# Scratch of q, k and x laid out for rows of 8 KB, with fewer and wider transfers

### Which function is being tuned?

```python
x = layernorm(x)                                 # over all 2048 channels of a token
y = einsum('blhc,hoc->bloh', x.reshape(b, l, 512, 4), W)     # 3 outputs of 512
y = (y - mean(y)) * rsqrt(var(y) + eps) * gamma + beta
q, k, v = (y_o @ qkv_w[o].T for o in range(3))   # 16 heads of 32
q, k = rope(q, pos), rope(k, pos)
p = softmax(where(mask, q @ k.T / sqrt(32), -1e30))
attn = p @ v
h = rat_write(x, attn, ...)                      # hidden state, needs the normed x again
# then a second read, an MLP of width 2048, a second write, and a product
# with a 2048 x 2048 matrix of signs
```

### What does the change do?

The scratch of q and k is laid out with the rope rows outside and the heads inside, so the two heads of a pair lie side by side, 8 KB for each partition. A pair's operands come in 4 transfers instead of 12; one that fills two stacks with the same data reads its source twice. The scaled x is stored in 4 pieces of 128 partitions for each block, each after its own scaling, instead of 4 groups of 32 partitions after the last one; its partitions are now ordered by c, then h, then j as the scratch has them, and the weights on the host are permuted to fit. The reload of x waits for its own piece to be read instead of the whole block.

```diff
-PARTS = ((0, 0, 1), (0, 1, 0))
+PARTS = (((0, 2 * HD, 0), (2 * HD, STACK, 1)), ((0, HD, 1), (HD, STACK, 0)))
...
-def rows_of_x(t, x_c, c, n):
-    q = P // C
-    return (t["X"][c * q:(c + 1) * q, n % 2], x_c[c][:, :, n * T:(n + 1) * T])
+def scaled_piece(t, xn_s, a, n):
+    return (t["X"][:, n % 2, a * C:(a + 1) * C], xn_s[n, a].rearrange("c h j t -> (c h) j t"))
...
-    i, row = e // (NH // 2), e % (NH // 2) * (HD // 2)
+    i, g = e // (NH // 2), e % (NH // 2)
     for o in range(2):
-        for j, k in enumerate(PARTS[o]):
-            for half in range(2):
-                at = j * HD + half * (HD // 2)
-                yield (tiles[o][at:at + HD // 2],
-                       qk_s[o, k, b, i, half, row:row + HD].rearrange("(e r) t -> r e t", e=2))
+        for first, last, k in PARTS[o]:
+            src = qk_s[o, k, b, i, :, :, g:g + 2].rearrange("half r e t -> (half r) e t")
+            if last - first > HD:
+                src = src.unsqueeze(0).to_broadcast([(last - first) // HD, HD, 2, L])
+            yield (tiles[o][first:last], src)
...
                 for n in range(2, NB):
                     half = n % 2
-                    eng.wait_ge(xn_out[half].sem, xn_out[half].at(n // 2 - 1, C))
-                    eng.wait_ge(rd.sem, rd.at(n - 2, 3 * HC))
+                    eng.wait_ge(xn_out[half].sem, xn_out[half].at(n // 2 - 1, HC))
                     for a in range(HC):
+                        eng.wait_ge(rd.sem, rd.at(n - 2, 2 * HC + a + 1))
                         eng.dma_start(*piece_of_x(t, io["x_read"], a, n)).then_inc(x_in[half].sem, x_in[half].unit)
...
-                        eng.dma_start(io["qk_s"][OUTPUT[s], k, b, u // 2, u % 2, :, h * T:(h + 1) * T], tile[a][:].bitcast(F32)
+                        eng.dma_start(io["qk_s"][OUTPUT[s], k, b, u // 2, u % 2, :, :, h * T:(h + 1) * T].rearrange("r g t -> g r t"), tile[a][:].bitcast(F32)
...
-                        eng.wait_ge(xn.sem, xn.at(n, X_SCALED + HC))
-                        for c in range(C):
-                            src, dst = rows_of_x(t, io["xn_c"], c, n)
+                        for a in range(HC):
+                            eng.wait_ge(xn.sem, xn.at(n, X_SCALED + a + 1))
+                            src, dst = scaled_piece(t, io["xn_s"], a, n)
                             eng.dma_start(dst, src).then_inc(xn_out[n % 2].sem, xn_out[n % 2].unit)
...
-        loaded = [ev(f"loaded{a}", per=12, unit=16) for a in range(2)]
+        loaded = [ev(f"loaded{a}", per=4, unit=16) for a in range(2)]
...
-                        eng.dma_start(pieces(v)[b][:], io["xn"][:, c * HC:(c + 1) * HC, tokens(v)]).then_inc(h_in[b].sem, h_in[b].unit)
+                        eng.dma_start(pieces(v)[b][:], io["xn_s"][v, :, c].rearrange("a h j t -> (h j) a t")).then_inc(h_in[b].sem, h_in[b].unit)
...
-    io["qk_s"] = nc.dram_tensor("qk_scratch", [2, 2, B, 2, 2, P, L], F32, kind="Internal").ap()
+    io["qk_s"] = nc.dram_tensor("qk_scratch", [2, 2, B, 2, 2, HD // 2, NH // 2, L], F32, kind="Internal").ap()
...
-    xn = nc.dram_tensor("xn_scratch", [NF, P, B * L], F32, kind="Internal").ap()
-    io["xn"] = xn.rearrange("f p t -> p f t")
-    io["xn_c"] = [xn[c * HC:(c + 1) * HC].rearrange("a (j h) t -> h (a j) t", j=C) for c in range(C)]
+    io["xn_s"] = nc.dram_tensor("xn_scratch", [NB, HC, C, P // C, C, T], F32, kind="Internal").ap()
```

More of the change, by code:

```diff
@@ L245, in z_place @@
             return 1 if (n, s) == (NB - 1, 1) else 0
-        xn_out = [ev(f"xn_out{a}", per=C, unit=16) for a in range(2)]
+        xn_out = [ev(f"xn_out{a}", per=HC, unit=16) for a in range(2)]
         xm, xv = ev("xm", per=2), ev("xv", per=HC + 1)
@@ L366, in _ @@
                             eng.wait_ge(stored[a].sem, stored[a].at(0, 2 * (unit_of(L // T, 0) // UNITS)))
-                        eng.wait_ge(xn_out[0].sem, xn_out[0].at(NB // 2 - 1, C))
+                        eng.wait_ge(xn_out[0].sem, xn_out[0].at(NB // 2 - 1, HC))
                         eng.wait_ge(rd.sem, rd.at(NB - 2, 3 * HC))
@@ L375, in _ @@
                         load_turns(n)
-                eng.wait_ge(first_in.sem, first_in.at(k=12))
+                eng.wait_ge(first_in.sem, first_in.at(k=4))
                 for half in range(2):
-                    eng.wait_ge(xn_out[half].sem, xn_out[half].at(NB // 2 - 1, C))
+                    eng.wait_ge(xn_out[half].sem, xn_out[half].at(NB // 2 - 1, HC))
             @block.tensor
@@ L1082, in maxima @@
                     if m == 0 and n:
-                        eng.wait_ge(loaded[n % 2].sem, loaded[n % 2].at((n - 1) // 2, 12))
+                        eng.wait_ge(loaded[n % 2].sem, loaded[n % 2].at((n - 1) // 2, 4))
                     ring_free(eng, n, ("max", m))
@@ L2489, in read_by_rows @@
         for h in range(q):
-            e[:, h, :, :, h] = w.reshape(NF, q, o, C)[:, h].transpose(2, 0, 1)
+            e[:, h, :, :, h] = w.reshape(HC, q, C, o, C)[:, h].transpose(3, 0, 1, 2).reshape(C, NF, o)
         return e.reshape(P, NF, o, q)
@@ L2494, in read_gb, with by_quarters @@
         return np.stack([g.reshape(o, HC, P), b.reshape(o, HC, P)]).transpose(3, 0, 1, 2)
+    def by_quarters(w):
+        return w.reshape(P // C, C, *w.shape[1:]).swapaxes(0, 1).reshape(w.shape)
     def small(w):
@@ L2532, in layouts @@
         "x": x.reshape(B * L, HC, P, C).transpose(3, 1, 2, 0).reshape(NF, P, B * L),
-        "x_read": x.reshape(NB, T, HC, C, P // C, C).transpose(0, 2, 5, 4, 3, 1).reshape(NB, HC, P, C * T),
+        "x_read": x.reshape(NB, T, HC, P // C, C, C).transpose(0, 2, 5, 3, 4, 1).reshape(NB, HC, P, C * T),
         "pos": np.broadcast_to(pos_BxS.reshape(GROUPS, 1, TG), (GROUPS, HD // 2, TG)).reshape(P, TG),
@@ L2541, in layouts @@
         "read1": read_by_rows(L0_xattn_attn_read_w, 3),
-        "read1_gb": read_gb(L0_xattn_attn_read_g, L0_xattn_attn_read_b, 3),
+        "read1_gb": by_quarters(read_gb(L0_xattn_attn_read_g, L0_xattn_attn_read_b, 3)),
         "read2": read(L0_xattn_mlp_read_w, 2),
         "read2_gb": read_gb(L0_xattn_mlp_read_g, L0_xattn_mlp_read_b, 2),
-        "qkv": np.concatenate([halves(L0_xattn_qkv_w[:2]), L0_xattn_qkv_w[2:]]).reshape(3, H, HC, P).transpose(3, 0, 2, 1).reshape(P, 3 * HC * H),
+        "qkv": by_quarters(np.concatenate([halves(L0_xattn_qkv_w[:2]), L0_xattn_qkv_w[2:]]).reshape(3, H, HC, P).transpose(3, 0, 2, 1)).reshape(P, 3 * HC * H),
         "wall_a": wall(L0_xattn_attn_wod_w, L0_xattn_attn_wab_w).transpose(1, 0, 2),
```

### What does the profiler show before the change?

The page is one execution under the profiler, slowest core; times in us unless marked ns, Lnnn a source line. Parts: engine busy times, 40 slices in busy tenths (PEclk is TensorE's granted clock), DMA queues, the critical chain, the costliest instruction groups (busy, mean ns, idle before and its releaser), DMA issues.

```text
span 2121.3 us, 25086 instructions
## 1 busy us (share of the span) xinstructions
PE 1901.5 (90%) x9562; PEld 1321.9 (62%) x9562; DVE 1314.1 (62%) x1659; ACT 890.2 (42%) x1191; POOL 345.3 (16%) x300
## 2 busy tenths in 40 slices
PE   4789887899899983699899999999999999989997
PEld 0335445555555552377677777677777777667786
DVE  4566767566566649769468459567459567578110
ACT  4646654477676761361362530262530261432000
POOL 0013433324323500000000001100001100011011
PEclk8889998699999996799999999999999999999999
DMA  7547456999999915357467659577559668669675
GB/s 262 162 110 215 130 150 172 305 293 295 296 287 297 304 40 208 144 194 280 156 255 294 223 174 259 168 288 283 218 171 267 190 252 292 253 163 256 155 184 120
DMA packets 137853, 464.71 MB, mean 219 GB/s; under 512 B 32128, under 2 KB 32768, under 8 KB 120320
## 3 DMA queue, kind: packets, MB, share of 16 engines
q1 hardware_dynamic: 105136, 324.16, 48.3%
q0 software_dynamic: 30432, 128.46, 19.6%
q10 hardware_dynamic: 2160, 10.43, 1.4%
HBM read 323.79 MB, written 139.20 MB: 218 GB/s over the span
## 4 chain that ended last, share of the span: by engine, by line
PE 43%; DVE 10%; ACT 4%; DMA 2%; issue 2%; SPq 0%; POOLq 0%; POOL 0%; DVEq 0%; ACTq 0%
PE ps L1964 15%; PE ps L1770 8%; PE ps L1772 7%; PE ps L1771 7%; DMA up<-up_s_scratch 2%; DVE Y L2290 2%; PE ps L1829 1%; PE ps L1838 1%; ACT L1993 1%; PE ps L1867 1%; DVE hidden L2233 1%; DVE hidden L2239 1%; PE ps L1879 1%; DVE hidden L2236 1%; PE ps L1790 1%
## 5 line engine op out<-in xcount | busy, mean ns | idle before, releaser
L1964 PE MATMUL ps<-XH,sign_half 128*128 128x512 f32 x768 | 305.6, 398 | 4.4 <-DVE product_scaled L2388 4.4
L1964 PE MATMUL ps<-XL,sign_half 128*128 128x512 f32 x768 | 301.0, 392 | 0.0
L1770 PE MATMUL ps<-ZH,up 128*128 128x512 f32 x512 | 204.4, 399 | 14.1 <-DVE ZL L2319 8.9
L1197 ACT ACTIVATE probs<-ps 128x512 f32<-128x512 f32 (+3 forms) x384 | 176.3, 490 | 95.7 <-PE ps L1112 73.9
L1771 PE MATMUL ps<-ZL,up 128*128 128x512 f32 x512 | 200.3, 391 | 0.0
L1772 PE MATMUL ps<-ZH,up 128*128 128x512 f32 x512 | 200.2, 391 | 0.0
L1964 PEld LDWEIGHTS ps<-XH,sign_half 128*128 128x128 f32 x768 | 145.3, 189 | 45.5 <-issue 9.4
L1964 PEld LDWEIGHTS ps<-XL,sign_half 128*128 128x128 f32 x768 | 145.3, 189 | 31.9 <-issue 1.9
L1296 DVE CUSTOM_DVE_ANT_0 masked_scores<-ps,wide_mask 128x128 f32<-128x128 f32 (+3 forms) x256 | 120.7, 486 | 67.2 <-PE ps L1086 66.2
L1127 PE MATMUL ps<-probs,values 128*32 128x512 f32 (+3 forms) x768 | 137.7, 500 | 0.0
L1127 PE MATMUL ps<-probs,ones_sum 128*32 128x512 f32 (+3 forms) x768 | 137.7, 500 | 0.0
(11 more groups left out here) (366 smaller groups left out, 4048.1 us busy)
## 6 DMA issues: line engine op xcount, KB each, us to landing
sign_half<-sign_s_scratch SPq DMA_DIRECT2D x128, 512.0 KB, 5.0
up<-up_s_scratch SPq DMA_DIRECT2D x58, 1024.0 KB, 6.4
proj<-proj_s_scratch SPq DMA_DIRECT2D x58, 640.0 KB, 4.0
X<-in_x_read POOLq DMA_DIRECT2D x16, 1024.0 KB, 9.2
xn_scratch<-X SPq DMA_DIRECT2D x16, 1024.0 KB, 14.8
sign_raw<-in_sign SPq DMA_DIRECT2D x32, 512.0 KB, 5.7
sign_s_scratch<-sign_raw SPq DMA_DIRECT2D x32, 512.0 KB, 6.9
up_s_scratch<-weight_split SPq DMA_DIRECT2D x16, 1024.0 KB, 10.3
```

What stands on the lines that cost most here:

```text
L1197: eng.activation(PT[p % NPT][:, e, 0:w], ps[:, score_bank(v, p, e), 0:w], ACT.Exp, scale=HD ** -0.5).then_inc(ex.sem, ex.unit)
L1770: eng.matmul(out_ap, lh, rh, start=start, stop=False, skip_group_check=True)
L1964: mm = eng.matmul(ps[:, sign_bank(m)], s, x[:, n], start=n + w == 0, stop=n == NF - 1 and w == len(operands) - 1, skip_group_check=True)
```

### How fast was the old version?

| | before |
|---|---|
| median of 3 runs | 2123.54 us |
| lowest, highest | 2118.36, 2124.84 us |
| the profiled execution | 2123.09 us, span 2121.3 us |
| PE busy | 1901.5 us (90%) |
| DVE, ACT, POOL busy | 1314.1, 890.2, 345.3 us |
| DMA | 464.71 MB in 137853 packets, mean 219 GB/s |

### What did the forecast say?

TensorE was taken to bound the kernel in the attention stage. The sum 2123.5 - 1.5 - 1 = 2121 us was drawn down to 2120 us for better DMA flow, with 2111 to 2129 us holding it 8 times in 10.

### What happened to the run time?

Run time went up by 13.2%.

The changed kernel takes 2398.74 us (median of 3 runs, 2396.91 to 2398.92) against 2123.54 us before: 1.132 times as long, with a 95% interval of 1.129 to 1.135. The profiled execution has a span of 2397.1 us, 275.8 us more than before. Bytes moved are the same (464.69 against 464.71 MB), in 125628 packets in place of 137853.

The account below looks back on a forecast made before the run.

Parts of the forecast that it names:

- The transfers run a pair ahead of their use: Attention stage: q and k transfers precede use by a pair, so full DMA engines delay weight preparation, not scores; no size.
- 1.5 us from wider loads: Attention-stage q and k loads: 8 of 12 issues fewer per pair, same bytes, 8 KB rows; 1.5 us saved.
- ceiling of 4.8 us: Attention stage: waits of PE, its weight loads and VectorE, at most 4.8 us to be had, 1.5 counted.
- 1 us from the scaled x: Read stage: store of x by 128 partitions lands sooner and its reload comes earlier, saving 1 us.
- The way to the slower side: After the read stage: moved transfers open another slow-clock stretch, costing 17 us, giving 2140 us; chance of slower 0.13.

### Why was the prediction wrong?

Forecast was 2120 us, within 2111 to 2129; measured was 2398.74 us against 2123.54 before.

**The main cause.** The change fills a stack that holds the same data twice by one transfer of 64 partitions whose source pattern begins with a repeat of 2. Such a transfer does not spread over the 16 DMA engines: two of them do its work. Two such transfers for each pair of heads carry 1 MB; other traffic lands late behind them (the load of values after 29.1 us in place of 7.7), and TensorE waited 180.4 us for operands where it had waited 0.7. With each doubled stack filled by two transfers of 32 partitions instead, and all else as in the change, the kernel took 2114.84 us against 2115.85 of the kernel before on the same chip. With nothing repeated but the same 1 MB read by patterns of 2 x 16 rows, also to 32 partitions at a time, it took 2366.69 us. So it is the outermost dimension of 2 that costs, 251 us without any repeat, and not the 8 KB rows or the 64 partitions. The full repeat cost 283 us (2398.74 - 2115.85, on different chips); where the other 32 us come from is open.

That two engines do the work is read from the stretches in which TensorE waits for the operands and little else moves. From 458 to 470 us of the changed kernel the mean busy share of the 16 engines is 0.13, which is 2 / 16, at 53 GB/s; from 564 to 572 us of the kernel with 2 x 16 rows it is again 0.13 at 53 GB/s; the kernel whose loads have no leading 2 has 0.97 and 344 GB/s from 458 to 470 us. An estimate from these rows fits the delay: from 440 to 470 us the changed kernel moves 145 GB/s x 30 us = 4.35 MB. The two engines carry the 1.05 MB of the doubled stacks and 2 / 16 of the other 3.30 MB, together 1.46 MB, which at 53 GB/s takes 28 us; from the first operand issue of that pair to the matmul that needs it the trace shows 29.8 us.

The Trainium skill, "DMA: Bandwidth & Descriptors", section "Why a DMA increments its semaphore by 16 and not by 1", states that a transfer runs on the largest number of engines up to 16 that divides the slowest dimension of both access patterns, and its section "Rules for kernel authors" warns of just this leading broadcast. By that rule the doubled stacks run on 2 engines and the patterns of 32 rows on 16, and the trace agrees: a share of 0.13 and waits of 180.4 us with the one, a share of 0.97 and no waits with the other.

**"The transfers run a pair ahead of their use, so full DMA engines delay the weight preparation that shares them, not the scores."** This is the step that failed. It held for transfers of 16 partitions, whose median landings were 5.0 to 6.9 us: 0.7 us of waits. It was carried over to the new ones as "the same bytes", with fewer issues. Their latency was not looked at again: from first issue to use it rose to 29.8 us, longer than the 26.8 us that a pair of heads took before (428.5 / 16). With that the lead is gone. SP issues everything in order and waits for a store of the sign matrix that is itself behind the operands (30 waits of together 296.6 us, where the same 30 took 170.2), so the next operands go out late, and a pair now takes 42.3 us (676.0 / 16).

**1.5 us from wider loads.** The prediction gave them this little, as nothing on the path would wait for the relief of the queue. (Its ceiling of 4.8 us adds the waits of matmuls and of weight loads, 0.7 and 1.3 us, which are the same waits seen twice.) Where the loads spread over the engines the term was under-sized, and the gain was given back by the stores. Two kernels with the same stores compare here: with the new loads but without the repeat the attention stage lasted 409.8 us, and with the old loads of 16 partitions and 4 KB rows 426.1 us, so wide loads are worth about 16 us, an estimate. TensorE was busy 99.47 of 100 us in place of 93.42 between 520 and 620 us. That is one trace of each, on two chips where the kernel before took 2115.85 and 2118.14 us, and the first of the two has the new store and reload of the scaled x as well.

**The stores, which the prediction left out.** The new layout makes the 64 stores of q and k begin with a dimension of 8. Alone, on the kernel before, such stores (with one unused row for each head in the scratch) cost 13.7 us (2131.89 against 2118.14, ratio 1.0068, 1.0044 to 1.0093). VectorE waits longer for buffers of projected q and k to be stored (12.6 us in place of 2.8), and attention starts 5.0 us later; where the other 9 us come from is open. In the changed kernel attention started 22.0 us late: 5.6 us remain without the repeat, and the other 16 come with the doubled stacks of the first pair, issued at 334 us just ahead of the last stores.

**1 us from the scaled x, stored in pieces of 128 partitions and reloaded earlier.** The store landed in 5.8 us in place of 14.8 and POOL's wait of 38.4 us went away, both as forecast; that it is worth little in time was not measured alone. It is also in the kernel whose loads have no leading 2, whose time equals that of the kernel before.

**The way to the slower side.** A slow clock was named, at 17 us for one stretch (which prices all 50 us of it, though TensorE was busy in 39.79). It came, but as a consequence: while TensorE had a gap in nearly every pair, its granted clock over the attention stage was 0.72 in place of 0.93 (of its upper level of 2.4 GHz), and it was busy 451.51 us in place of 396.45, which is 55 of the 275.8 us. With the repeat kept for q alone the waits fell to 82.2 us, but TensorE was busy 454.72 us, so this part stayed whole, and with it 62% of the loss (2290.2 us, one run). A way by which the transfers themselves would slow down had no place among the chances.

### What carries over to other kernels?

When a transfer is merged or widened, look at the first dimension of both access patterns, not at bytes and issues: here a leading 2, by a repeat or by two blocks of rows, cost 251 and 283 us, and a leading 8 in stores came with 14 us, of which 5 are traced. Fill a doubled stack by two transfers with their 32 rows outermost, which cost nothing here (2114.84 against 2115.85 us). A prefetch that runs one pair ahead hides a transfer only as long as its landing takes less than a pair; compute the landing of the new one against that period.

### What did the runs show of the hardware?

A DMA share of 0.52 over 675 us hid two engines that held up the stage, as a mean over 16 engines does. They are seen in a short window where TensorE waits for a transfer: there the share was 0.13 at 53 GB/s, in two kernels.

Such waits leave gaps in TensorE's work, 9 to 15 us in nearly every pair with the full repeat and mostly 4 to 9 us with half of it. Behind the gap that ends at 470 us TensorE was busy for 8 us at a granted clock of 0.50 (its lower level of 1.2 GHz). This part of the loss did not shrink with the waits: 0.154 us for a matmul with all of them, 0.152 with less than half, against 0.128 before.
